# Score passes on half-filled rows, rewritten as pairs of 64-row matmuls

**Profile.** The page is one execution under the profiler, slowest core; times in us unless marked ns, Lnnn a source line. Parts: engine busy times, 40 slices in busy tenths (PEclk is TensorE's granted clock), DMA queues, the critical chain, the costliest instruction groups (busy, mean ns, idle before and its releaser), DMA issues.

```text
span 376.8 us, 6131 instructions
## 1 busy us (share of the span) xinstructions
PE 362.8 (96%) x2267; PEld 281.0 (75%) x2288; DVE 221.3 (59%) x462; ACT 173.1 (46%) x313; POOL 87.4 (23%) x74
## 2 busy tenths in 40 slices
PE   7998999999999999999999999999999999999993
PEld 4886866677766766667777788888888888888882
DVE  3778676777447685753558755434533543456666
ACT  5567435566345756693443443224343432223332
POOL 9715320000011001594000132244443223000000
PEclk9999999999999999999999999999999999999997
DMA  7500000000000095000000052222012200001012
GB/s 260 201 0 0 2 4 6 0 5 2 5 0 5 0 312 198 6 3 3 2 0 0 2 169 86 83 83 81 26 60 83 83 0 0 2 0 50 36 56 83
DMA packets 8921, 18.82 MB, mean 50 GB/s; under 512 B 960, under 2 KB 2240, under 8 KB 8896
## 3 DMA queue, kind: packets, MB, share of 16 engines
q1 hardware_dynamic: 7328, 15.34, 11.7%
q10 hardware_dynamic: 1568, 3.15, 2.5%
HBM read 16.12 MB, written 2.10 MB: 48 GB/s over the span
## 4 chain that ended last, share of the span: by engine, by line
PE 90%; DVE 4%; DMA 2%; ACT 1%; issue 1%; SPq 1%; DVEq 0%
PE bank L385 80%; PE bank L434 5%; PE bank L523 3%; DMA wqkv_raw<-w_qkv 1%; DMA QT<-max_rows 1%; PE bank L542 1%; PE bank L568 1%; DVE qkv_rows L903 1%; SPq L271 1%; PE bank L479 0%; DVE stats L1091 0%; DVE y L1089 0%; DVE neg_max L925 0%; DVE mag L1037 0%; DVE q_int L1086 0%
## 5 line engine op out<-in xcount | busy, mean ns | idle before, releaser
L385 PE MATMUL bank<-x1T_hi,gate_up_hi 128*128 128x512 f32 x176 | 68.7, 390 | 0.6 <-issue 0.6
L385 PE MATMUL bank<-x1T_hi,gate_up_lo 128*128 128x512 f32 x176 | 68.5, 389 | 0.0
L385 PE MATMUL bank<-x1T_lo,gate_up_hi 128*128 128x512 f32 x176 | 68.5, 389 | 0.0
L751 ACT ACTIVATE probs<-bank 128x512 f32<-128x512 f32 x96 | 50.4, 598 | 38.7 <-PE bank L385 38.6
L1048 DVE TENSOR_TENSOR val<-silu_g,bank 128x512 f32<-128x512 f32 x22 | 15.1, 687 | 60.1 <-PE bank L385 58.1
L385 PE MATMUL bank<-QT,KT 128*128 128x256 f32 (+1 forms) x128 | 44.4, 419 | 0.5 <-DMA QT<-max_rows 0.5
L933 DVE TENSOR_REDUCE neg_max<-bank 128x2 f32<-128x512 f32 x64 | 40.9, 678 | 2.3 <-PE bank L385 2.3
L364 POOL TENSOR_TENSOR gate_up_lo<-gate_up_raw,gate_up_hi 128x1024 fp32r<-128x1024 f32 x11 | 27.2, 2482 | 63.2 <-ACT gate_up_hi L762 63.2
L833 ACT ACTIVATE sign<-val 128x512 bf16<-128x512 f32 x22 | 13.9, 631 | 60.2 <-DVE val L1048 60.2
L385 PE MATMUL bank<-KT,QT 128*128 128x512 f32 (+1 forms) x128 | 39.6, 409 | 1.3 <-DVE qkv_rows L903 1.3
L385 PEld LDWEIGHTS bank<-x1T_hi,gate_up_hi 128*128 128x128 f32 x176 | 33.0, 188 | 7.6 <-issue 1.0
(11 more groups left out here) (109 smaller groups left out, 641.6 us busy)
## 6 DMA issues: line engine op xcount, KB each, us to landing
gate_up_raw<-w_gate_up SPq DMA_DIRECT2D x11, 512.0 KB, 3.5
w_down_raw<-w_down SPq DMA_DIRECT2D x11, 256.0 KB, 3.8
x<-x_tok ACTq DMA_DIRECT2D x1, 2048.0 KB, 12.5
out<-y SPq DMA_DIRECT2D x8, 256.0 KB, 2.0
wqkv_raw<-w_qkv SPq DMA_DIRECT2D x4, 384.0 KB, 5.0
xT_raw<-xT SPq DMA_DIRECT2D x1, 1024.0 KB, 4.9
wo_raw<-w_o ACTq DMA_DIRECT2D x1, 1024.0 KB, 5.2
xT_raw<-xT SPq DMA_DIRECT2D x4, 128.0 KB, 5.1
```

The lines of the kernel that those rows point to most:

```text
L385: return nc.tensor.matmul(out, lhsT, rhs, start=start, stop=stop, skip_group_check=shared)
L751: nc.scalar.activation(dst, src, ACT.Exp, scale=SCALE).then_inc(exp_done, 1)
```

**Starting point.**

| | before |
|---|---|
| time, median of 3 (lowest to highest) | 378.83 us (378.73 to 379.14) |
| span of the profiled execution | 376.8 us |
| TensorE matmul busy | 362.8 us (96%) |
| TensorE weight load busy | 281.0 us (75%) |
| VectorE busy | 221.3 us (59%) |
| ScalarE busy | 173.1 us (46%) |
| TensorE's share of the chain that ended last | 90% |

**Reference program.**

```python
q = (x @ Wq + bq).reshape(b, t, h, hd).transpose(0, 2, 1, 3)      # h = 32, hd = 16
k = (x @ Wk + bk).reshape(b, t, kvh, hd).transpose(0, 2, 1, 3)    # kvh = 8
v = (x @ Wv + bv).reshape(b, t, kvh, hd).transpose(0, 2, 1, 3)
k = jnp.repeat(k, rep, axis=1); v = jnp.repeat(v, rep, axis=1)    # rep = 4
scores = jnp.einsum('bhqd,bhkd->bhqk', q, k) * scale + mask       # causal, -inf above the diagonal
out = jnp.einsum('bhqk,bhkd->bhqd', jax.nn.softmax(scores, axis=-1), v)
x = _layernorm(x + out.transpose(0, 2, 1, 3).reshape(b, t, d) @ Wo + bo)
inter_q = jnp.trunc(jnp.clip(silu(gate) * up * 128.0, -128.0, 127.0)).astype(jnp.int8)
x = _layernorm(x + jnp.trunc(jnp.clip(down(inter_q) * 128.0, -128.0, 127.0)).astype(jnp.int8))
```

**Modification.** In `scores1` each bank held two heads that share a QT tile; both came from one 128-row matmul with 512 columns. Now each bank belongs to one half of the rows: four 64-row matmuls with 256 columns, in two pairs, and then both masks. In `scores_t` the two 512-column matmuls read 64 rows each, without the zero half, and follow one another; the masks come behind them. Both functions now wait for both of their banks before the first matmul. The maxima are stored in an order that fits. `scores0` and the third bank of `scores_t` stay as they were.

```diff
             def scores1(s):
...
+                if s:
+                    pe.wait_ge(max1, 2 * s)
                 for c in range(2):
-                    if s:
-                        pe.wait_ge(max1, 2 * s - 1 + c)
-                    mm(bank[1 + c][:, :], QT[:, 2 * g + c, bh * T + P:bh * T + T], KT[:, :, g, bh * T:bh * T + T],
-                       True, False, True)
-                    mm(bank[1 + c][:, :].rearrange("p (h k) -> p h k", h=2)[:, :, P:T], identity_bf[:, :],
+                    for a in range(2):
+                        rows = slice(a * W4, (a + 1) * W4)
+                        mm(bank[1 + a][:, c * T:(c + 1) * T], QT[rows, 2 * g + c, bh * T + P:bh * T + T],
+                           KT[rows, a, g, bh * T:bh * T + T], c == 0, False, True)
+                for a in range(2):
+                    mm(bank[1 + a][:, :].rearrange("p (h k) -> p h k", h=2)[:, :, P:T], identity_bf[:, :],
                        later_keys[:, 0:2, :], False, True, True).then_inc(s1_done, 1)
...
                 q = QT[:, 2 * g:2 * g + 2, bh * T:bh * T + T]
+                if s:
+                    pe.wait_ge(exp_done, 3 * (s - 1) + 2)
+                else:
+                    pe.wait_ge(kv_biased, 6)
                 for a in range(2):
-                    if s:
-                        pe.wait_ge(exp_done, 3 * (s - 1) + a + 1)
-                    elif a == 0:
-                        pe.wait_ge(kv_biased, 6)
-                    mm(bank[3 + a][:, :], KT[:, a, g, bh * T:bh * T + P], q, True, False, True)
+                    rows = slice(a * W4, (a + 1) * W4)
+                    mm(bank[3 + a][:, :], KT[rows, a, g, bh * T:bh * T + P], q[rows], True, False, True)
+                for a in range(2):
                     mm(bank[3 + a][:, :].rearrange("p (h c q) -> p h c q", h=2, c=2)[:, :, 0, :], identity_bf[:, :],
                        early_queries[:, 0:2, :], False, True, True).then_inc(st_done, 1)
...
-                    nc.vector.tensor_reduce(neg_max[:, u, 1, REP * v + 2 * a:REP * v + 2 * a + 2],
+                    nc.vector.tensor_reduce(neg_max[:, u, 1, REP * v + a:REP * (v + 1):2],
```

**Effect.** The edit cost 0.9% of the run time.

The changed kernel takes 382.42 us (381.19 to 383.68, 4 runs), the kernel before 378.99 us (378.73 to 379.40) beside it: ratio 1.009, 95% interval 1.0064 to 1.0116. It is 3.4 us slower.

What follows compares the result with a forecast made beforehand. TensorE alone was taken to bound the attention steps. Per step, 0.43 us less streaming against 0.30 for division changes net of gaps gave 0.13 us, times 32 about 4 us less: 375 us, range 368 to 386.

Steps and rivals of the forecast that it cites:

- TensorE alone sets the time in the steps: Attention steps, 60 to 84 us: TensorE busy 24.00 of 24.00 us, VectorE 17.16, ScalarE 15.30; 32 steps of 3.49 us.
- The two halves of the array run together and save 0.43 us per step: Score passes of each step: streaming halves if both array halves work in parallel, 2 x 0.21 = 0.43 us less.
- A change of division costs 0.11 us, four of them 0.46 per step: Into and out of each pair of 64-row passes: four added changes of the array's division per step, 0.11 us each.
- Four gaps of 0.04 us between pass and mask go, 0.16 per step: Four score-pass and mask pairs per step: their gaps are replaced, taking 0.16 off the 0.46 us and leaving 0.30.
- the forecast of -0.13: Net gain claimed per attention step: 0.43 us less streaming against 0.30 us for division changes, so 0.13 us less.
- The earlier waits cost nothing: Waits that come earlier: no cost, since VectorE and ScalarE have about 1 us or more to spare per step.
- The rival of 385 us, in which loads of different halves do not overlap: Six weight loads per step instead of four, 0.11 us each, not overlapping: 0.19 us more per step; slower had 0.38.

**Why the prediction missed.**

The forecast was 4 us faster, 375 us; the kernel became 3.4 us slower, 382.4 us. That lies in the range of 368 to 386, on the other side of no change.

**The main cause.** The 64-row passes use the array as two tiles of 64 rows, the whole-array passes as one of 128. Each visit to the 64-row division, a stretch of 64-row passes between whole-array passes, costs TensorE about 0.30 us beyond its streaming: 0.10 us until the array is free on the way in, 0.11 us for a first weight load that nothing hides, 0.10 us on the way out. The changed kernel makes two such visits in each plain step, 0.6 us, and saves 0.43 us of streaming and about 0.10 us of gaps between passes and masks. A plain step (one without a transposition of maxima) went from 3.49 to 3.57 us. With the 64-row passes of a step gathered in one visit a plain step took 3.27 us and the kernel 378.3, 0.3% less than the kernel before. With masks put between them so that there are three visits, a step took 3.88 us and the kernel 391.6. So one visit more is 0.30 and 0.31 us. The total is shown by these runs; its three parts are read from the spacing of starts, and no run changed one of them alone.

**TensorE alone sets the time in the steps: right.** It was busy 24.00 of 24.00 us from 60 to 84 us before and after.

**The two halves of the array run together and save 0.43 us per step: right.** With all 64-row passes put on the same half, two heads of each four left out and the others computed twice, a step took 4.03 us instead of 3.57, and the kernel 396.8 us.

**A change of division costs 0.11 us, four of them 0.46 per step: the step that failed.** The price was read off the start of the value passes (67.17), 0.11 us after the passes ahead of them should have ended. But a matmul's recorded start behind such a change is the start of its load (67.17 for both), and it streams only after that. What was read is the wait until the array is free, without the load. For 128-column weights the load adds 0.11 us: the same two 512-column passes of 64 rows are recorded 0.51 us long where they open a visit and 0.40 us where their load went ahead. What it adds for the 32-column weights of the value passes, no run shows. Two visits are about 0.62 us, not 0.46. The Trainium skill, TensorE: Matmul & The Clock Gate, "LDWEIGHTS (loading the stationary operand)", gives the length of a load in nanoseconds as its columns over 1.2 and says that the rows don't matter; that makes an estimate of 107 ns for 128 columns. The 0.11 us of the 64-row loads agrees; the loads' own records, 0.19 us each, are longer. The Trainium skill, TensorEngine Tiling (Array Packing), "Key Properties", says that a change of mode drains the engine; the 0.10 us on each side agrees.

**Four gaps of 0.04 us between pass and mask go, 0.16 per step: too much.** Masks behind both passes instead of between them, with no other change but the joined waits, gave 0.03 us per step, not the 0.08 that two of the four gaps would be. By what is left of the sum for the changed step (+0.62 for visits, -0.43 for streaming, +0.08 measured in all) about 0.10 went, where 0.16 was booked; no run measured this term in the changed kernel. The two errors together are 0.22 us per step, and take the forecast of -0.13 to about the measured +0.08.

**The earlier waits cost nothing: wrong, by little.** True in the plain steps. In the opening TensorE waits for VectorE anyway, and the joined wait lets the first of two passes wait for the second bank too: 0.57 us idle at 35.91 us and 0.56 at 52.95. The order and the waits alone, with 128-row passes, made the kernel 379.7 us, ratio 1.0017 (1.0000 to 1.0034).

**The rival of 385 us, in which loads of different halves do not overlap: right direction, wrong mechanism.** Two 64-row loads took 0.19 us together, the recorded length of one. What could not be hidden was the first load of each visit.

**What the trace leaves.** The profiled executions differ by 2.6 us, the medians by 3.4. Of the 2.6 us, 0.6 are lost before the plain steps: TensorE is level in both at 24.5 us, and comes to the first value passes at 56.73 us before and at 57.34 after; the two joined waits and the first visits lie between. About 2.0 us are left for the steps behind them.

```profile
56.73 0.86 PE L385 MATMUL bank<-probs,v_ones 128*32 128x256 f32 x16
```

```profile
52.95 0.50 PE L385 MATMUL bank<-KT,QT 64*128 64x256 f32 x4 [0.56 <-DVE neg_max L938]
...
57.34 0.86 PE L385 MATMUL bank<-probs,v_ones 128*32 128x256 f32 x16
```

Two of the four runs of the changed kernel had a mean clock of 0.991 and took 383.0 and 383.7 us, the other two 0.995 and 0.996 and 381.2 and 381.8 us. The kernel with three visits, also at 0.991, shows a stretch near 57 us at half clock, right behind gaps of TensorE; that the slower two runs had the same is a guess and not shown. Its windows (busy time of PE, PEld, DVE, ACT, POOL, then clock, DMA share, GB/s):

```profile
54.00:56.00 2.00, 1.59 (x10) 0.90 (x10) 1.37 (x3) 0.00 (x0) 0.87 (x2) 0.80 0.00 0
56.00:58.00 2.00, 2.00 (x9) 1.32 (x7) 0.87 (x2) 1.26 (x3) 0.00 (x0) 0.50 0.00 0
```

**What to carry to other kernels.**

Count the visits to another division of the TensorE array before the columns they save. Here a visit cost 0.30 us. At full clock, where 256 columns stream in about 0.11 us, that is some 700 streamed columns, an estimate of what a visit has to save. A visit that saved 512 did not pay (3.53 against 3.49 us per step), one that saved 1,024 did (3.27 against 3.49). Put all passes of one division next to each other and the whole-array passes behind them. Behind a change of division read the price from the spacing of what streams on both sides, not from the recorded start of the first matmul.

**What the runs showed of the hardware.**

- Between float32 whole-array passes the weight load is hidden even at 256 columns (starts 0.12 us apart with loads of 0.19 us). Across a change of division the first load is not, and that is as dear as the wait for the array on one side.
- The load of a bf16 mask behind a float32 pass is not hidden either. In the kernel before it begins at 68.92, when the 512 columns begun at 68.69 have streamed, and the pair of score pass and mask takes 0.36 us for 0.32 of streaming:

```profile
68.92 0.10 PEld L385 LDWEIGHTS bank<-later_keys,identity_bf 128*128 128x128 bf16 x1 [0.16 <-issue]
```

- In the kernel with one visit and the transposition behind the masks, a wait of 1.77 us of TensorE for a DMA at 143 us was followed by windows at 0.50 and 0.70 of the clock, so that the wait was paid about twice. The transfer was no slower than in the other kernels; TensorE reached it a microsecond sooner. Faster steps can meet this at a transfer that had time to spare.
